# Eight-core attention and mixture of experts: slot indices by one-hots and matmul products, a seventh weight buffer, a three-step last sum, moved transposes

## What was changed

- The token of each slot is no longer scattered to DRAM. VectorE splits each slot number into `hi` (of 40) and `lo` (of 128), makes one-hots of both, and 32 matmuls of 128x80 sum the products into PSUM, from where `idxx` is formed. The scatters, the table `TL` and its zeroing and reading back are gone. The table pieces run after every product, not after every second.
- Pair 0 has a second buffer, `spare`, in the half of `xb` that the first shared half has used up. Groups of blocks take turns between the two; pair 0 of a group's first block is fetched two blocks ahead, always (no skip where the expert stays the same). `xg` has two buffers by block, and its gathers come ahead of the pairs.
- Last sum: three pieces a tile in place of four or five. The final scaling of tile f-1 comes after the first product of tile f, and the `YS` rows are gathered four tiles ahead, into buffers in another order.
- Attention: the transposes of x1 come after the first q projection, those of q-hat after the first v projection, ScalarE's copy likewise. The read of the ranks is split, and its first part comes before the residual.

```diff
+GRP = [min(_b // 3, NSMALL) for _b in range(NBLK)]
+P0_SLOT = [0] + [_g % 2 for _g in GRP] + [0]
...
-    TL = nc.dram_tensor("TL", [NSLOT, 1], I32, kind="Internal")
...
+    xbv = xb[:].rearrange("p (h k t) -> p h k t", h=2, k=8)
+    spare = sb("spare", 8192, BF16, off=pos[0] - 4 * 8 * T // 2)
...
+    NTL = NSLOT // 128
+    ohl = sb("ohl", 4096, BF16, off=f0)
+    ohpf = sb("ohpf", 32 * 2 * NTL, BF16, off=f0 + 16384)
+    ohh = sb("ohh", 32 * NTL, BF16, off=f0 + 16384 + 5120)
+    ohg = sb("ohg", 32 * NTL, BF16, off=f0 + 16384 + 7680)
...
+    YBUF = [0, 0, 1, 1, 0, 0, 2, 2, 3, 3, 4, 4, 0, 0, 1, 1]
+
     def yslot(f, k):
-        if f < 8:
-            return ya[:, (f % 2) * 2048 + k * 1024:(f % 2) * 2048 + (k + 1) * 1024]
-        return yb[(f - 8) // 2][:, (f % 2) * 2048 + k * 1024:(f % 2) * 2048 + (k + 1) * 1024]
+        buf = ya if YBUF[f] == 0 else yb[YBUF[f] - 1]
+        return buf[:, (f % 2) * 2048 + k * 1024:(f % 2) * 2048 + (k + 1) * 1024]
+
+    def ysame(f):
+        return [x for x in range(f) if YBUF[x] == YBUF[f] and x % 2 == f % 2]
...
+        def pair_buf(seq, s):
+            return spare if s == 0 and P0_SLOT[seq] else ring[s]
+
+        def pair_sem(seq, s):
+            return s_spare if s == 0 and P0_SLOT[seq] else s_slab[s]
+
         def pair_ready(eng, seq, s):
-            eng.wait_ge(s_slab[s], 16 * (seq + 1))
+            n = len([x for x in range(seq + 1) if s > 0 or P0_SLOT[x] == P0_SLOT[seq]])
+            eng.wait_ge(pair_sem(seq, s), 16 * n)
...
         def pair_free(gp, seq, s):
-            if seq == 1:
+            prev = max([x for x in range(seq) if s > 0 or P0_SLOT[x] == P0_SLOT[seq]], default=-1)
+            if prev == -1:
+                n, d = G_A, D_A
+            elif prev == 0:
                 n, d = 8 * (s + 1), D_A
             else:
-                n, d = G_OF[seq - 2] + 4 * (s + 1), D_OF[seq - 1]
+                n, d = G_OF[prev - 1] + 4 * (s + 1), D_OF[prev]
             if s >= 4:
                 gp.wait_ge(s_dmm, d)
...
-            for c in range(3):
-                store_shared(sy, c)
-            sy.wait_ge(s_tl, 32 * 16)
-            sy.dma_start(out=idxx[:], in_=TL[:].rearrange("(c p) one -> p (c one)", p=128),
-                         allow_slow_non_contiguous=True).then_inc(s_idxx, 16)
-            for c in range(3, 8):
+            for c in range(8):
...
                 for c in range(nsub(b)):
-                    if b > 0:
-                        gp.wait_ge(s_tmm, T_OF[b - 1] + min(c + 1, nsub(b - 1)))
+                    if b > 1:
+                        gp.wait_ge(s_tmm, T_OF[b - 1])
                     col = XCOL[b] + c
                     gp.indirect_dma_start(
-                        out=xg[:, c * 1024:(c + 1) * 1024], out_offset=None, in_=XG[:],
-                        in_offset=bass.IndirectOffsetOnAxis(idxx[:, col:col + 1], 0)).then_inc(s_xg[c], 16)
+                        out=xg[:, (b % 2) * 2048 + c * 1024:(b % 2) * 2048 + (c + 1) * 1024], out_offset=None, in_=XG[:],
+                        in_offset=bass.IndirectOffsetOnAxis(idxx[:, col:col + 1], 0)).then_inc(s_xg[2 * (b % 2) + c], 16)
...
-            gp.wait_ge(s_tab, 1)
-            gp.wait_ge(s_tlz, 16)
-            gather_pair(0, 0)
-            gather_pair(0, 1)
-            for k in range(2):
-                for f in range(NT):
-                    gp.indirect_dma_start(
-                        out=TL[:], out_offset=bass.IndirectOffsetOnAxis(idxy[:, 16 * k + f:16 * k + f + 1], 0),
-                        in_=tok[:, f:f + 1], in_offset=None).then_inc(s_tl, 16)
-                if k == 0:
-                    gather_pair(0, 2)
-            gp.wait_ge(s_idxx, 16)
+            gp.wait_ge(s_idxw, 1)
+            for s in range(3):
+                gather_pair(0, s)
+            gp.wait_ge(s_idxx, 1)
             for q in range(2):
                 gp.wait_ge(s_x1bst[q], 16 * NT // 2)
             gather_x(0)
+            gather_x(1)
             for s in range(3, NPAIR):
                 gather_pair(0, s)
-            gather_x(1)
             for b in range(1, NBLK):
-                for s in range(2):
-                    gather_pair(b, s)
                 if b + 1 < NBLK:
                     gather_x(b + 1)
-                for s in range(2, NPAIR):
+                nxt = b + 2 if b % 3 == 1 else None
+                if nxt is not None and nxt < NBLK:
+                    gather_pair(nxt, 0)
+                for s in range(0 if b % 3 else 1, NPAIR):
                     gather_pair(b, s)
             for s in range(4):
                 pair_free(gp, NBLK + 1, s)
@@ -433,34 +441,31 @@
                 gp.wait_ge(s_yst[q], 16 * len([u for u in range(U_Y, U_FIN) if u % 3 == q]))
...
             def gather_y(f):
-                if f < 8:
-                    if f >= 2:
-                        gp.wait_ge(s_fst, f - 1)
-                elif f % 2 == 0:
-                    gp.wait_ge(s_umm, G_OF[NBLK] + 8 * ((f - 8) // 2 + 1))
+                if ysame(f):
+                    gp.wait_ge(s_fy, ysame(f)[-1] + 1)
+                elif YBUF[f] > 0:
+                    gp.wait_ge(s_umm, G_OF[NBLK] + 8 * YBUF[f])
                 for k in range(2):
                     gp.indirect_dma_start(
                         out=yslot(f, k), out_offset=None, in_=YS[:],
                         in_offset=bass.IndirectOffsetOnAxis(idxy[:, 16 * k + f:16 * k + f + 1], 0)
...
             gather_y(0)
             gather_y(1)
             for s in range(4, NPAIR):
                 pair_free(gp, NBLK + 1, s)
                 shared_pair(s)
+            gather_y(2)
+            gather_y(3)
             for f in range(NT):
                 gp.wait_ge(s_fst, f + 1)
                 vv = mv[:, 32 + 2 * (f % 4) + 1:32 + 2 * (f % 4) + 2]
                 gp.tensor_tensor(vv, vv, cfs("eps"), ALU.add).then_inc(s_pl, 1)
                 gp.wait_ge(s_pl, f + 1)
                 gp.tensor_tensor(mv[:, 40 + f:41 + f], vv, cfs("mhalf"), ALU.pow).then_inc(s_fr, 1)
-                if f + 2 < 8:
-                    gather_y(f + 2)
-                if f in (1, 3, 5, 6):
-                    q = {1: 0, 3: 1, 5: 2, 6: 3}[f]
-                    gather_y(8 + 2 * q)
-                    gather_y(9 + 2 * q)
+                if f + 4 < NT:
+                    gather_y(f + 4)
...
-                if i >= 2:
-                    x1_transpose(i - 2)
                 for h in range(2):
+                    if h == 1 and i >= 2:
+                        x1_transpose(i - 2)
                     te.wait_ge(s_wq[h], 16)
                     if h == 0 and i > 1:
                         te.wait_ge(s_oe, 2 * (i - 2) + 2)
...
-                te.wait_ge(s_qhat, 2 * i + 2)
-                for p in range(8):
-                    mm = te.transpose(bankb(4)[:, p * 128:(p + 1) * 128], qhat[:, p * 128:(p + 1) * 128], idb)
-                mm.then_inc(s_qtmm, 1)
                 for h in range(2):
                     if h == 0:
                         te.wait_ge(s_kr, 2 * i + 2)
                     else:
+                        te.wait_ge(s_qhat, 2 * i + 2)
+                        for p in range(8):
+                            mm = te.transpose(bankb(4)[:, p * 128:(p + 1) * 128], qhat[:, p * 128:(p + 1) * 128], idb)
+                        mm.then_inc(s_qtmm, 1)
                         te.wait_ge(s_qr, 2 * i + 1)
                     proj(pbank(i, 4 + h), xsrc(i), wv[h], s_vmm)
                 if i >= 2:
...
+                    elif c == 1 and not last:
+                        te.wait_ge(s_idxx, 1)
...
+            te.wait_ge(s_oh, 1)
+            for c in range(32):
+                mm = te.matmul(bank(7, 0, 2 * NTL), ohl[:, c * 128:(c + 1) * 128],
+                               ohpf[:, c * 2 * NTL:(c + 1) * 2 * NTL], start=(c == 0), stop=(c == 31))
+            mm.then_inc(s_ixmm, 1)
...
-                sc.wait_ge(s_qtmm, i + 1)
-                sc.activation(qt, bankb(4), AF.Copy).then_inc(s_qte, 1)
                 for h in range(2):
+                    if h == 1:
+                        sc.wait_ge(s_qtmm, i + 1)
+                        sc.activation(qt, bankb(4), AF.Copy).then_inc(s_qte, 1)
                     sc.wait_ge(s_vmm, 2 * i + h + 1)
                     sc.activation(vtok[:, h * 512:(h + 1) * 512], bank((8 * i + 4 + h) % 3), AF.Copy).then_inc(s_vev, 1)
...
+            def route_run(g):
...
+                local(ve.tensor_scalar(xk, xk, -FAR, None, ALU.mult))
+                settle()
+                first = 3 * (NBLK // 3)
+                wf = v3(wix[:, 0:first * NPAIR], NBLK // 3)[:, :, 0]
+                local(ve.tensor_tensor(wf, wf, v3(xk[:, 0:first], NBLK // 3)[:, :, 0], ALU.add))
+                local(ve.tensor_tensor(wix[:, first * NPAIR:first * NPAIR + 1], wix[:, first * NPAIR:first * NPAIR + 1],
+                                       xk[:, first:first + 1], ALU.add))
+                settle()
+                ve.tensor_copy(idxw[:], wix).then_inc(s_idxw, 1)
...
```

(120 more changed lines are left out.)

15 lines of the change are left out of this document (5 added, 10 removed).

## The computation

```python
q = phi(SCALE * x @ Wq.T); k = phi(x @ Wk.T); v = x @ Wv.T      # phi(t) = elu(t) + 1
gate = sigmoid(x @ Wg.T + bg)
S = g_t * S + k_t (outer) v_t;  y_t = q_t @ S                   # one scan over all tokens
x = layernorm(x + y @ Wo.T)

def expert(x, Wg, Wu, Wd): return silu(x @ Wg.T) * (x @ Wu.T) @ Wd.T    # 1024 -> 2048 -> 1024
probs = sigmoid(x @ Wr.T + rb); scores, idx = top_k(probs, 2)
out = expert(x, shared)
for e in range(8):
    out = out + cw[..., e:e+1] * expert(x, Wg[e], Wu[e], Wd[e])  # cw: 0 where e was not taken
x = layernorm(x + out)
```

## Where the time went without the edit

| | |
|---|---|
| time, median of 3 (lowest to highest) | 1946.98 us (1940.09 to 1949.79) |
| profiled execution: its own time / span of its slowest core | 1936.95 / 1935.4 us |
| spans of the eight cores | 1894.8 to 1935.4 us, mean granted clock 0.947 to 0.954 |
| busy share PE / DVE / ACT / POOL | 87% / 34% / 22% / 14% |
| DMA queue of the gathers and weight loads (software) | 50.5% of 16 engines, 169.69 MB |
| chain that ended last | PE 58%, DMA 23%, DVE 8%, issue 6% |

### Profiler output for the unedited kernel

How to read it: one execution, slowest core, us unless ns; L and a number is a source line. 1 busy time by engine, 2 the same in 40 slices (tenths; PEclk the granted TensorE clock), 3 DMA queues, 4 the chain that set the end, 5 groups by cost and what they waited for, 6 DMA issues and landing times.

```text
span 1935.4 us, 34785 instructions; the slowest of 8 cores (1894.8 to 1935.4 us)
## 1 busy us (share of the span) xinstructions
PE 1685.3 (87%) x12992; PEld 1059.5 (55%) x12992; DVE 656.1 (34%) x1302; ACT 425.5 (22%) x907; POOL 272.2 (14%) x305
## 2 busy tenths in 40 slices
PE   5998888888889959798897988989989899899956
PEld 2444554444444425586575765767757677554422
DVE  2445666676633201121121211112211122114567
ACT  2233444444422101121111211112111122111100
POOL 2000000000000331121111211112111121011220
PEclk9999999999989969899999999999999999899978
DMA  9935111111183497349488395792966929699783
GB/s 153 183 59 88 55 56 56 55 56 56 45 152 56 66 88 160 86 84 176 97 140 173 82 173 122 121 191 66 175 136 112 189 71 176 139 179 233 249 277 114
DMA packets 67425, 239.12 MB, mean 124 GB/s; under 512 B 23680, under 2 KB 27904, under 8 KB 61120
## 3 DMA queue, kind: packets, MB, share of 16 engines
q0 software_dynamic: 42384, 169.69, 50.5%
q1 hardware_dynamic: 24880, 67.22, 10.1%
HBM read 711.27 MB, written 45.65 MB: 391 GB/s over the span
## 4 chain that ended last, share of the span: by engine, by line
PE 58%; DMA 23%; DVE 8%; issue 6%; ACT 2%; another core or an unknown queue 1%; POOL 1%; DVEq 0%; SPq 0%; ACTq 0%; POOLq 0%
PE PS L703 25%; PE PS L714 16%; DMA ring<-WALL,idxw 16%; PE PS L472 11%; PE PS L591 3%; DMA ya<-YS,idxy 2%; DMA xp<-XPW 2%; DMA xg<-XG,idxx 1%; PE PS L566 1%; DVE xf L1081 1%; DVE qhat L1088 1%; DVE xf L1408 1%; DVE bst L1110 1%; DVE bst L1423 1%
## 5 line engine op out<-in xcount | busy, mean ns | idle before, releaser
L703 PE MATMUL PS<-xgt,ring 128*128 128x256 bf16 (+1 forms) x5888 | 575.0, 260 | 46.6 <-DMA ring<-WALL,idxw 29.4
L703 PEld LDWEIGHTS PS<-xgt,ring 128*128 128x128 bf16 x5888 | 508.2, 99 | 111.0 <-issue 52.8
L714 PE MATMUL PS<-ring,hbuf 128*128 128x512 bf16 x1760 | 406.1, 391 | 82.1 <-DMA ring<-WALL,idxw 35.7
L1216 DVE TENSOR_TENSOR hbuf<-sg,PS 128x256 bf16<-128x256 bf16 (+2 forms) x432 | 183.3, 426 | 623.6 <-PE PS L703 531.4
L714 PEld LDWEIGHTS PS<-ring,hbuf 128*128 128x128 bf16 x1760 | 174.1, 100 | 306.0 <-issue 116.6
L921 ACT ACTIVATE sg<-PS 128x256 bf16<-128x256 f32 (+2 forms) x432 | 166.7, 388 | 659.4 <-PE PS L703 581.1
L391 POOL DMA_INDIRECT ring<-WALL,idxw x138 | 137.1, 993 | 839.7 <-PE PS L703 424.3
L703 PE MATMUL PS<-xb,ring 128*128 128x512 bf16 x1024 | 223.6, 381 | 7.3 <-DVE hbuf L1216 6.2
L703 PEld LDWEIGHTS PS<-xb,ring 128*128 128x128 bf16 x1024 | 100.3, 98 | 129.4 <-issue 10.9
L1401 DVE COPY xf<-PS 128x512 f32<-128x512 f32 x39 | 27.0, 692 | 298.8 <-PE PS L714 298.8
L967 ACT ACTIVATE xf<-PS 128x512 f32<-128x512 f32 x39 | 23.3, 597 | 313.0 <-PE PS L714 313.0
(11 more groups left out here) (192 smaller groups left out, 1104.5 us busy)
## 6 DMA issues: line engine op xcount, KB each, us to landing
ring<-WSH POOLq DMA_DIRECT2D x12, 2048.0 KB, 37.7
YS<-xf SPq DMA_DIRECT2D x39, 512.0 KB
xf<-XR SPq DMA_DIRECT2D x16, 512.0 KB, 4.2
X1F<-xf SPq DMA_DIRECT2D x16, 512.0 KB, 3.1
xf<-X1F SPq DMA_DIRECT2D x16, 512.0 KB, 5.6
OUT<-xf SPq DMA_DIRECT2D x16, 512.0 KB
xp<-XPW POOLq DMA_DIRECT2D x4, 1024.0 KB, 45.6
xb<-XW POOLq DMA_DIRECT2D x4, 1024.0 KB, 90.0
```

Of the source, the lines that this page charges most:

```text
L703: mm = te.matmul(bank(2 * up + c % 2, 0, n), ring[q][:, up * 4096 + k * 512 + ii * 128:up * 4096 + k * 512 + (ii + 1) * 128], rhs(k, half) ...
L714: mm = te.matmul(bank(4 + 2 * (c % 2) + oh), hbuf[:, ki * 1024 + hcol:ki * 1024 + hcol + 128], ring[s][:, w0:w0 + 512], start=(ki == 0), s ...
L1216: ve.tensor_tensor(hout, sg[:, (m % 2) * 512:(m % 2) * 512 + n], bank(2 + m % 2, 0, n), ALU.mult).then_inc(s_h, 1)
```

## A guess before measuring

The prediction took TensorE to bound nearly all of the span, so that its idle time and clock count; 12 (attention) + 26 (dispatch) + 20 (routed blocks) + 25 (end) = 83 us, from 1947 to 1864 us, range 1828 to 1900.

## On the chip

The edit saved 5.0% of the run time.

| | before | after |
|---|---|---|
| time, median of 4 (lowest to highest), us | 1944.96 (1940.09 to 1949.79) | 1846.63 (1844.68 to 1850.16) |
| ratio, 95% interval | | 0.9496 (0.9467 to 0.9526) |
| profiled execution: span of the slowest core, us | 1935.4 (core 1) | 1844.9 (core 6) |

The account below looks back on a forecast made before the run.

Parts of the forecast that it names:

- Attention, 12 us forecast: Attention: moving both sets of transposes behind one more projection saves 12 of 42 us of TensorE waits.
- Dispatch, 26 us forecast: Between 620 and 700 us and at the second block's rows: dropping the scatters saves net 26 us.
- 20 us for work held up by the scatters: Between 620 and 700 us: many tiny writes hold up everything else, instructions included; about 20 us come back without them.
- 10 for the wait for rows: Second block: the 10.4 us wait for its rows goes, since they are requested before the weight pairs.
- 4 for the one-hots: Dispatch: the one-hot products and the wait for the indices cost some 4 us.
- Routed blocks, 20 us faster forecast: Changes of expert: one pair of six fetched early shortens each queue, saving 20 of 65 us of weight-pair waits.
- The feared cost of loading pair 0 always: DMA queue: constant weight gathers and rows fetched four tiles ahead delay weights and rows; 1960 us, chance of slower 0.02.
- End, 25 us forecast: Last 85 us: three pieces a tile finish tiles 0 to 7 before the second down product; 25 of 37 us idle.

## Afterwards

### Why the time came within the range, and four terms were mis-sized

The forecast was 1864 us, 83 us less; it came to 1846.6 us, 98 us less. Main cause of the outcome: two things that took pauses from TensorE, and with them stretches at a lower clock. The transposes of the attention moved behind work that was ready, with the read of the ranks ahead of the residual; that is worth 36.7 us: with this part undone the kernel took 0.9687 of before, not 0.9496. And the 32 scatters of small words were dropped: put back with nothing depending on them, they cost cores 0 to 3 34.6 us in the first down products, and cores 4 to 7 1.7. Stage by stage, as the prediction had them:

**Attention, 12 us forecast, 36.6 measured.** TensorE waited 27.2 us for the normed tile and 14.9 for q-hat; the forecast counted 12 of these 42, since what follows the transposes moves too and would take most of the gain back. That step failed. The two waits fell by 27.5 us, to 13.3 and 1.3: behind half of the v projection the transposes find q-hat ready, and what needs them comes behind the other half. Two more terms were left out of the sum. The read of the ranks was moved too, and its 8.1 us of waits went (against 5.4 more for the mask). And a pause costs more than its length: with only q-hat's transposes put back, TensorE's idle time on core 1 was 16 us less than with all moves undone, but its busy time 13 us more, at a granted clock of 0.93 and not 0.95, and the matmuls behind the pause for q-hat took 465 ns each and not 392 (379 in the kernel after); 2.9 us were left of the gain. So of the 33.8 us that moving q-hat's transposes too gives, over half is the busy time. From before to after TensorE's idle time in the attention fell on core 1 from 62 to 33 us and its busy time from 396 to 389. Why a pause in this place lowers the clock so much more than the longer waits with all moves undone do is not shown.

**Dispatch, 26 us forecast, 38.4 measured.** The forecast took 20 us for work held up by the scatters and 10 for the wait for rows, less 4 for the one-hots. Right in kind for cores 0 to 3: the scatters held up work that does not depend on them. The step that was mis-sized is the 20: on the slowest core, of die 0, the gaps are 23.9 us in 13 waits, and the matmuls between them were slow, at a granted clock of 0.69 from 660 to 700 us; put back, the scatters cost 34.6 us. On die 1 there are no gaps, and by its waits (26.0 to 29.1 us for gathered rows) the loss came from the chain scatters, table, gathered rows, of which the forecast had 10 us; no run shows that part by itself. The one-hots cost TensorE 1.3 us of matmuls (32 of 128x78; there are 39 columns of 128 slots, where the text on the change says 40) and the indices no wait at all, where some 4 us were counted. The clock of that stretch went from 0.84 to 1.00.

**Routed blocks, 20 us faster forecast, 5.6 slower measured.** The forecast: one pair of six fetched early shortens the queue at each change of expert, 20 of the 65 us of waits for pairs. This step was wrong. It counted how long the loads take and not their order in the queue. Pair 0 of the next group is requested ahead of the small block's own pair 0; that one writes nothing, but lands only when the 14 us load ahead of it has. Waits of 1.4 to 11.3 us before the six small blocks behind a change of expert (27 to 51 us in all, by core) took back what the seventh buffer saved. With the early load behind them these waits are gone, and the waits for weights fall from 81 to 38 us on one core; the stage then takes 892 us against 902 on cores 0 to 3. Even so only a quarter of the 43 us arrives, since small blocks without a pause run into ScalarE and VectorE (24 us of waits on that core). The feared cost of loading pair 0 always does not show: 169.67 MB on that queue, 169.69 before, and 169.67 as well with one buffer and the skip.

The Trainium skill, DMA: Bandwidth & Descriptors, Queues, rings and completion order, says of the queues of SyncE and ScalarE that on each DMA engine descriptors are consumed in ring order, and that a later one may still finish before an earlier one; for GpSimd's queue this trace agrees with the order, with the small block starting 14.5 us after the pair ahead of the early load had landed.

**End, 25 us forecast, 14.4 measured.** The forecast: three pieces a tile get the sums of tiles 0 to 7 done in time, worth 25 of 37 us of idle time. The mechanism fits: tiles 0 to 7 are summed before the down products end their first part. Before, tile 8's adds began so late that TensorE stood still for 20.8 us:

```profile
1839.40 13.98 PE L714 MATMUL PS<-ring,hbuf 128*128 128x512 bf16 x64
1874.13 30.58 PE L714 MATMUL PS<-ring,hbuf 128*128 128x512 bf16 x128 [20.75 <-DVE xf L1373]
```

After, core 6, TensorE runs gate, up and down in two unbroken stretches, but the first comes after a new pause:

```profile
1716.52 59.08 PE L708 MATMUL PS<-xb,ring 128*128 128x512 bf16 x259 [15.31 <-DVE hbuf L1234]
1775.43 55.42 PE L719 MATMUL PS<-ring,hbuf 128*128 128x512 bf16 x251
```

From the last product of gate and up to the end it is 65.7 us, not 96.7. What was left out is that three pieces a tile pull the loads of more tiles into gate and up, where the DMA engines are full, and VectorE works in order: waiting 18.6 us for the rows of tile 2, it keeps back the product that TensorE needs. VectorE, core 6 of after:

```profile
1694.48 0.69 DVE L1234 TENSOR_TENSOR hbuf<-sg,PS 128x512 bf16<-128x512 bf16 x1 [1.00 <-PE PS L708]
1713.77 1.28 DVE L1483 SCALAR_TENSOR_TENSOR xf<-yb,c,xf 128x1024 f32<-128x1024 f32 x1 [18.60 <-DMA yb<-YS,idxy]
...
1715.69 0.68 DVE L1234 TENSOR_TENSOR hbuf<-sg,PS 128x512 bf16<-128x512 bf16 x1
```

The stage of gate and up is 16.6 us longer, over half of the 31.0, but this one wait does not explain all of it. Requesting these rows ahead of the last weights took 2.3 us off: 128.9 us for the stage instead of 131.2, with TensorE's longest wait 5.9 us and not 15.3, and VectorE's waits moved to other loads (22.1 us for the residual on one core). The granted clock of the stretch is lower as well, 0.93 and 0.96 on two cores after and 0.96 on one with the rows requested first, where one of before had 0.99. That the full DMA engines are the limit there is argued from their share (0.87 to 0.90) and from this run; a run with fewer bytes was not made. Nor was the new order of the last sum undone by itself: the 31.0 us are read from the traces.

That the forecast came near is luck in good part: its errors have opposite signs, 37 us too little in the first two stages, 36 us too much in the last two.

### What to carry to other kernels

When a load is requested early into a queue that works in order, look at what stands behind it: also a request that moves nothing waited for the 14 us load ahead of it. Before you price a move by the wait it removes, read the clock and the busy time behind the wait: a run with 16 us less idle time was only 3 us faster, since its matmuls were slower. Two moves in one tile have to be valued together. Small pieces put between the products of an in-order engine must not wait for a transfer, or the engine that is fed by these products pays. And before a stage's gain of a few us is read from one profile, compare profiles of runs that leave the stage alone.

### What the runs showed of the hardware

- 32 scatters of 128 words of 4 bytes, 31 to 34 us of GpSimd's time, stretched a neighbouring stage of matmuls with no dependence on them from 48.3 to 82.9 us on cores 0 to 3 and to 50.0 us on cores 4 to 7. TensorE was busy for 22.2 of 50 us, at a granted clock of 0.67; the DMA engines moved 69 GB/s at a share of 0.50. ScalarE and VectorE stood still too (waits of up to 27.8 and 32.2 us put down to "remote" and "issue"). On cores 0 and 3 the DMA share was 0.02 from 660 to 680 us, in the midst of the gaps. That instructions arrive late would fit, since engines with no work in common stood still together; no row shows it, and why one die alone is hit stays open.
- The Trainium skill, DMA: Bandwidth & Descriptors, Queues, rings and completion order, says that one of a core's queue rows carries the refill of instructions and that a DMA engine takes turns between rows a packet at a time. No run here shows which of the two, the turns or the writes themselves, makes the wait.
- A small block's gate and up, freed of its pause, gave back half of it: the same block went from 24.7 us, 7.2 of them waiting for weights, to 21.1 us with none.
- In the attention, with x1's transposes moved and q-hat's right ahead of the v projections, the v matmuls of 128x512 took 453 to 469 ns each on the four cores looked at; with both in their old places 385 to 392 ns, and with both moved 379. The waits for q-hat ahead of them were 25.2, 15.1 and 1.6 us in all on core 1.
